# A graph layer's neighbour maximum: one accumulator per graph, or two for alternate rounds

### What is the reference?

```python
h_mod = einsum('bnme,ed->bnmd', cat(h_i, h_j), W_pre) + b_pre
mx = max(where(mask, h_mod, -1e9), axis=2); mn = min(where(mask, h_mod, 1e9), axis=2)
m = cat([mean, mx, mn, std]); m_all = cat([m, m * (log_deg / 4.86), m * (4.86 / max(log_deg, EPS))])
out = layernorm(x + cat([x, m_all]) @ W_post + b_post)
```

### Which lines change?

Even rounds are taken into `acc`, odd rounds into a new buffer `acc_odd`. ScalarE starts both by copying rounds 0 and 1, where it copied round 0 alone; VectorE takes rounds 2 to 12. A round waits for the write of the round two before it. The fold has a third part ahead of the others, the maximum of `acc` and `acc_odd` (128 x 1024), and its three parts stand together at the head of the next step, where round 1 of the next graph used to stand between the two parts. GpSimd waits for the last part of the fold before it splits the second half of the table.

```diff
+ROUNDS = FILLS - 2
+FOLDS = 3
...
+        acc_odd = sb("acc_odd", [P, 2, 2, N])
...
             def look_up(b, c, f):
-                if f == 2:
-                    wait(pe, s_acc0, b + 1)
-                elif f > 2:
-                    wait(pe, s_acc, (FILLS - 1) * b + f - 2)
+                if f in (2, 3):
+                    wait(pe, s_acc0, 2 * b + f - 1)
+                elif f > 3:
+                    wait(pe, s_acc, ROUNDS * b + f - 3)
                 else:
-                    wait(pe, s_acc, (FILLS - 1) * (b - 1) + FILLS - 2 + f)
+                    wait(pe, s_acc, ROUNDS * (b - 1) + ROUNDS - 1 + f)
...
-            def start_acc(b, c):
-                wait(act, s_round, FILLS * b + 1)
-                wait(act, s_fold, 2 * (b - 1))
-                nc.scalar.activation(acc[c % 2][:], ps_main[c % 2][:], ACT.Copy).then_inc(s_acc0, 1)
+            def start_acc(b, c, r):
+                wait(act, s_round, FILLS * b + r + 1)
+                wait(act, s_fold, FOLDS * (b - 1) if r == 0 else FOLDS * (b - 1) + 1)
+                to = acc[c % 2] if r == 0 else acc_odd
+                nc.scalar.activation(to[:], ps_main[(c + r) % 2][:], ACT.Copy).then_inc(s_acc0, 1)
...
                     if "M" in has and f == 0:
-                        start_acc(m, c - 2)
+                        start_acc(m, c - 2, 0)
                         msT_copy(m, c - 2)
+                    if "M" in has and f == 1:
+                        start_acc(m, c - 2, 1)
...
             def take_round(b, c, r):
                 wait(dve, s_round, FILLS * b + r + 1)
-                if r == 1:
-                    wait(dve, s_acc0, b + 1)
+                if r in (2, 3):
+                    wait(dve, s_acc0, 2 * b + r - 1)
                 else:
-                    wait(dve, s_acc, (FILLS - 1) * b + r - 1)
-                a = acc[c % 2][:]
+                    wait(dve, s_acc, ROUNDS * b + r - 3)
+                a = (acc_odd if r % 2 else acc[c % 2])[:]
                 nc.vector.tensor_tensor(a, ps_main[(c + r) % 2][:], a, ALU.max).then_inc(s_acc, 1)
 
             def fold(b, c, part):
                 a = acc[c % 2]
+                wait(dve, s_fold, FOLDS * b + part)
                 if part == 0:
-                    wait(dve, s_acc, (FILLS - 1) * (b + 1))
-                    wait(dve, s_fold, 2 * b)
+                    wait(dve, s_acc, ROUNDS * (b + 1))
+                    nc.vector.tensor_tensor(a[:], a[:], acc_odd[:], ALU.max).then_inc(s_fold, 1)
+                elif part == 1:
                     nc.vector.tensor_tensor(folded[:], a[:, 0], a[:, 1], ALU.max).then_inc(s_fold, 1)
                 else:
                     wait(dve, s_z_ps, b - 1)
-                    wait(dve, s_fold, 2 * b + 1)
                     nc.vector.tensor_tensor(best[c % 2][:], folded[:, 0, :], folded[:, 1, :], ALU.max).then_inc(s_fold, 1)
...
-                    if "M" in has and r:
+                    if "M" in has and r > 1:
                         take_round(m, c - 2, r)
...
-                    if "Z" in has and r in (0, 1):
-                        fold(n, c - 3, r)
+                    if "Z" in has and r == 0:
+                        for part in range(FOLDS):
+                            fold(n, c - 3, part)
...
                 if "Q" in has:
+                    wait(pool, s_fold, FOLDS * min(s - 2, B))
                     table_parts(s - 1, c - 1, 1)
```

More of the change, by code:

```diff
@@ L416, in z_nodes @@
                 if t == 0:
-                    wait(pe, s_fold, 2 * (b + 1))
+                    wait(pe, s_fold, FOLDS * (b + 1))
                 last = pe.matmul(zt, best[c % 2][:, t * P:(t + 1) * P], w_mx[:].rearrange("d j o -> d (j o)"),
```

### What does the profiler show before the change?

How to read it: one execution, slowest core, us unless ns; L and a number is a source line. 1 busy time by engine, 2 the same in 40 slices (tenths; PEclk the granted TensorE clock), 3 DMA queues, 4 the chain that set the end, 5 groups by cost and what they waited for, 6 DMA issues and landing times.

```text
span 661.4 us, 13468 instructions
## 1 busy us (share of the span) xinstructions
PE 589.8 (89%) x4419; PEld 419.9 (63%) x4419; DVE 596.8 (90%) x713; ACT 520.1 (79%) x1130; POOL 457.2 (69%) x625
## 2 busy tenths in 40 slices
PE   4789899988999999999999999999999999999874
PEld 2456676666676666666666666666666666667653
DVE  2797989989999999999999999999999999999984
ACT  3657878888888888888888888888888888888831
POOL 3954898975687677666787676667876776668711
PEclk9665999979999999999999999999999999999975
DMA  7540202000000000000000000000010000000000
GB/s 231 180 149 17 68 21 88 26 21 9 21 24 26 25 25 25 22 14 15 26 25 25 25 26 25 21 6 25 25 26 26 25 25 21 9 2 5 5 5 12
DMA packets 20119, 23.12 MB, mean 35 GB/s; under 512 B 3412, under 2 KB 11732, under 8 KB 20052
## 3 DMA queue, kind: packets, MB, share of 16 engines
q1 hardware_dynamic: 20052, 22.26, 11.2%
HBM read 20.15 MB, written 2.10 MB: 34 GB/s over the span
## 4 chain that ended last, share of the span: by engine, by line
PE 56%; DVE 31%; issue 6%; ACT 1%; POOL 0%; DVEq 0%; POOLq 0%
DVE acc L622 29%; PE ps_main L393 18%; PE ps_hot L349 10%; PE ps_a L362 5%; PE ps_b L374 4%; PE ps_b L418 3%; PE ps_b L414 3%; PE ps_b L415 3%; PE ps_a L343 2%; PE ps_b L336 2%; PE ps_a L320 2%; PE ps_b L403 2%; DVE table L612 1%; PE ps_a L329 1%; DVE deg L645 1%
## 5 line engine op out<-in xcount | busy, mean ns | idle before, releaser
L622 DVE TENSOR_TENSOR acc<-ps_main,acc 128x1024 f32<-128x1024 f32 x384 | 468.4, 1220 | 38.0 <-PE ps_main L393 24.5
L489 ACT ACTIVATE hot<-ps_hot,hot_bias 128x512 fp32r<-128x512 f32 x416 | 282.0, 687 | 12.1 <-PE ps_hot L349 12.0
L393 PE MATMUL ps_main<-hot,tableT 64*128 64x256 f32 x1664 | 216.7, 341 | 25.2 <-DVE acc L622 24.0
L393 PEld LDWEIGHTS ps_main<-hot,tableT 64*128 64x128 f32 x1664 | 129.3, 192 | 112.9 <-issue 60.6
L495 ACT ACTIVATE tableT<-ps_a 128x512 fp32r<-128x512 f32 (+1 forms) x224 | 127.0, 567 | 65.2 <-PE ps_a L362 58.3
L349 PE MATMUL ps_hot<-mask,sign 128*128 128x256 bf16 x832 | 170.2, 288 | 1.0 <-ACT sign L552 0.7
L780 POOL TENSOR_TENSOR parts<-table,parts 128x832 fp32r<-128x832 f32 x64 | 134.9, 2107 | 5.2
L362 PE MATMUL ps_a<-ident_r,parts 128*128 128x128 f32 x832 | 112.5, 258 | 26.7 <-ACT tableT L495 13.2
L362 PEld LDWEIGHTS ps_a<-ident_r,parts 128*128 128x128 f32 x832 | 85.2, 143 | 72.3 <-issue 66.9
L798 POOL TENSOR_TENSOR result<-y_out,rstd 128x128 f32<-128x128 f32 x32 | 12.8, 401 | 125.7 <-DVE rstd L639 125.7
L612 DVE TENSOR_TENSOR table<-table,ps_b 128x52 f32<-128x52 f32 (+2 forms) x192 | 82.8, 432 | 16.0 <-PE ps_b L336 15.8
(11 more groups left out here) (86 smaller groups left out, 635.7 us busy)
## 6 DMA issues: line engine op xcount, KB each, us to landing
adj_in<-in_adj_dram SPq DMA_DIRECT2D x32, 256.0 KB, 2.6
adj_all<-in_adj_dram SPq DMA_DIRECT2D x8, 1024.0 KB, 6.0
x_in<-in_x_dram SPq DMA_DIRECT2D x32, 64.0 KB, 1.8
out_dram<-result SPq DMA_DIRECT2D x32, 64.0 KB, 1.5
sign_f<-in_sign_dram SPq DMA_DIRECT2D x1, 832.0 KB, 4.4
w_ms<-in_L_gnn_W_post_dram SPq DMA_DIRECT2D x2, 48.0 KB
w_mx<-in_L_gnn_W_post_dram SPq DMA_DIRECT2D x2, 48.0 KB
w_fold<-in_L_gnn_W_post_dram SPq DMA_DIRECT2D x2, 48.0 KB
```

What stands on the lines that cost most here:

```text
L393: last = pe.matmul(ps_main[(c + f) % 2][:, j, r % 2, :], tableT[c % 2][rows, r, :], hot[c % 2][rows, r, :], start=True, stop=True)
L489: nc.scalar.activation(hot[c % 2][:, 2 * f:2 * f + 2, :], ps_hot[(c + f) % 2][:], ACT.Relu, bias=hot_bias[:, 0:1]).then_inc(s_hot, 1)
L622: nc.vector.tensor_tensor(a, ps_main[(c + r) % 2][:], a, ALU.max).then_inc(s_acc, 1)
```

### How fast was the old version?

| | |
|---|---|
| span of the profiled execution | 661.4 us |
| that execution's own time | 663.17 us |
| busy PE / DVE / ACT / POOL | 89% / 90% / 79% / 69% |
| the chain that ended last | PE 56%, DVE 31%, issue 6% |
| rounds taken by DVE (L622) | 384, 1220 ns each |
| start of `acc` by ACT (L521) | 32, 1026 ns each |
| GpSimd's subtraction (L780) | 64, 2107 ns each |
| mean granted TensorE clock | 0.942 of full speed |

### What was expected?

Steady steps of 18.8 us were taken as bound by TensorE's look-ups to round 7, then VectorE's rounds to round 12. 661.5 + 26 (29 steps x 0.9) - 1 = 686 us, 80% range 663 to 692.

### Did it help?

The edit cost 3.8% of the run time.

The changed kernel took 687.94 us (median of 4 runs, 685.59 to 690.75) against 661.97 us beside it: 1.0376 times as long, 95% interval 1.034 to 1.0412, so 26 us slower. Its profiled execution, the slowest of the four, took 690.75 us, with a span of 689.0.

A forecast was written before the change was run, and what follows sets the result against it.

The forecast's parts named there:

- What was taken from VectorE was off the path: Head of a step: removing round 1 (1.21 us) and the write wait pays nothing, as TensorE's look-ups carry the chain.
- ScalarE's copy of round 1: Head of a step: this 1.03 us copy delays the second hot copy by 0.3 us, hidden below the fold delay.
- the 512-wide fold stands still for GpSimd's subtraction: Head of a step: subtraction gets in between merge and next fold, round 4's look-up waits: +0.9 us a step.
- GpSimd's new wait: Ahead of the table's second half on GpSimd: the wait uses up slack; no time was put on it.
- The sum: Whole kernel: 29 steps x 0.9 = +26 us, less 1 at the end (1.7 saved, one merge of 1.3 gained).

### Why was the prediction right?

The kernel went from 662.0 to 687.9 us; the prediction was 686 us, slower.

**What was taken from VectorE was off the path: right.** The change takes one round of 1.22 us a step from VectorE and lets rounds follow each other without waiting for the last write. Both happen early in the step, where TensorE's look-ups set the pace. With the two new costs removed (GpSimd's subtraction moved behind the folds, ScalarE's copy of round 1 thinned) the kernel took 664.4 us, which can't be told from 663.0 for the kernel before, and its steady step was 18.75 us against 18.77. The step is the firmer evidence: in the whole time, 4.8 us lost ahead of the steady steps stand against 3.0 won in the last ones.

**The main cause: the 512-wide fold stands still for GpSimd's subtraction. Right.** The change puts three folds in a row on VectorE: the merge of the two accumulators, the 512-wide fold and the last fold. All read both inputs from SBUF, and so does GpSimd's subtraction of the table parts. It is issued while the merge runs, gets in as the merge lets go, and the 512-wide fold behind it takes 2.34 us instead of 0.69. Round 2 ends that much later, and the look-up of round 4, which needs its PSUM buffer, waits for it: the steady step grew from 18.77 to 19.67 us, 0.89 in the mean of 23 steps, where 0.9 was forecast. Moving that one subtraction behind the folds, with every instruction kept, brought the fold back to 0.69 us and the time from 687.9 to 676.7 us. The other way round, putting the two old folds next to each other in the kernel before, with one accumulator and nothing else changed, held the last fold up to 1.99 us (0.42 undisturbed) and took 702.4 us instead of 663.0.

The Trainium skill says under SBUF — State Buffer, Who interferes with whom, that a VectorE instruction with two SBUF inputs contends with a GpSimd instruction that reads SBUF. Under Summary: rules for kernel authors, the same page of the Trainium skill says that the second of the two to issue fully blocks until the first finishes. The traces agree on the blocking: 0.69 us of fold became 2.34, and the 1.65 us more are time in which the subtraction ran. They differ slightly on its end. The subtraction ended at 311.09 us and the fold at 311.64; the fold takes 0.69 undisturbed, so it ran from about 310.95, some 0.14 us before the recorded end of the subtraction (an estimate). The Trainium skill also says there, under Who interferes with whom, that a VectorE instruction with at most one SBUF input doesn't contend outside its two-port performance modes. Here too the trace agrees: a round, with one input in PSUM, took 1.21 us beside the subtraction.

**ScalarE's copy of round 1: mechanism right, size too small.** The forecast was that this copy delays the second hot copy (ScalarE's activation that writes one-hot rows) by 0.3 us, hidden behind the held-up fold. Counted from the start of round 12, that hot copy begins 4.06 us on instead of 3.54, so 0.52 us later. Of this, 0.15 us is ScalarE standing idle until the merge has read the single odd accumulator, which the forecast left out. TensorE waits 0.41 us for it. Hidden it is: thinning the copy alone (8 of 256 columns) left the step at 19.66 us. With the subtraction moved behind the folds it comes to light, and thinning it is then worth 12.3 us (676.7 to 664.4). This is why the two costs don't add: of 26 us, removing the first gives back 11. Removing the second alone gives back 4 (684.1 us), none of it in the steady steps. Removing both gives back nearly all.

**GpSimd's new wait (for the last fold, ahead of the second half of the table) only uses up slack: true, and too modest.** Without it the kernel took 702.7 us, 15 more, because the cast of the second half then holds up the last fold as well (0.98 us instead of 0.42).

**The sum: the steady steps right, the ends short.** It took 29 steps at 0.9 us, and 1 us less at the end. The trace has 23 regular steps, which grew by 20.6 us, as counted. For the other six the sum had 5.4 us, and 6.6 were lost ahead of the regular ones. At the end its own figures, 1.7 us saved and 1.3 spent, make 0.4 us less and not 1; measured were 0.4 us more. Of the last steps the one without any one-hot work did get faster, 17.55 us instead of 18.54. But the step that followed it was 1.12 us longer, as it has the merge, and the one before it was still 0.3 us longer. These add up to 27.6 us in the profiled execution, which was the slowest of four; that the median came out 26 us above the kernel before, and so within 2 us of 686, is partly luck.

The early loss was only read off the trace. GpSimd also adds up degrees there, TensorE stood 2.01 us for a subtraction that came late, and right after that, between 130 and 150 us, its granted clock was 0.50 of full speed, the 1.2 GHz level. Over 125 to 145 us the clock was 0.57 against 0.89 in the kernel before. With both costs removed a stretch at 0.50 stood there too, between 110 and 125 us, and 4.8 us were lost. Without GpSimd's new wait the clock was 0.92 over 125 to 145 us, and only 1.4 us were lost. So this loss seems to go with the clock; no run took that stretch apart.

### What carries over to other kernels?

Instructions of VectorE that read two SBUF operands should not stand in a row while GpSimd has SBUF work ready: each gap between two of them is where GpSimd gets in, and the next one pays for most of a GpSimd instruction (1.65 us of 1.96 here). Put something that reads PSUM between them, as the kernel before did, or make GpSimd wait ahead of the instruction that would collide, not ahead of the one after it. When a change adds two costs at the same place, removing them one at a time tells which one sets the pace, and only removing both tells what the change itself is worth.

### What did the runs show of the hardware beyond what was expected?

- A GpSimd cast with one input takes part in the exclusion as well. With GpSimd's new wait left out, a cast issued beside the 512-wide fold was held until that fold let go (1.33 us instead of 0.88), and then held up the last fold (0.98 us instead of 0.42).
- Rounds of 1.22 us into alternate accumulators start 1.13 to 1.14 us apart; into one accumulator, each waiting for the last one's write, they start 1.33 us apart. That wait costs 0.2 us each.
- The changed variants spread more than the kernel before: 670.55 to 680.05 us with the subtraction behind the folds, against 661.44 to 664.74. Within each trace the steady steps repeat within 0.05 us, but for one of 21.78 us in the kernel without GpSimd's new wait. The time goes in part with the granted clock: with both costs removed, the two executions with a mean of 0.968 took 655.5 us, and the three slowest, at 0.931 to 0.942, took 666.6 to 669.5. What sets the clock in the first 150 us stays open.
